# A Mamba scan stage: every fourth unit's input product moved to GpSimd, with its dt, state and sum pipeline rearranged

## The chip, the cores and the metric

One core of a Trainium2 chip. The metric is the device time of the whole program in microseconds, the median of three runs. Engines are named as in the profile: PE (TensorE matmul), PEld (its weight loads), DVE (VectorE), ACT (ScalarE), POOL (GpSimd) and SP (SyncE, which issues most DMAs).

## The reference

A block over x of shape [16, 96, 64, 64], in three parts: a group norm and a Mamba mixer (`L0_conv`), a spectral mixer (`L1_attn`) and a quantized MLP (`L1_ffn`). The change touches only the Mamba mixer. Per image, with 192 inner channels d, 16 states n and 4096 positions t:

```
xm, z = in_proj(conv2d(in_proj(x)))            # u -> two halves
xm    = silu(causal_conv1d(xm))
dt_r, B, C = split(xm @ xp_w, [12, 16, 16])
dt    = softplus(dt_r @ dt_w + dt_b)
h[d,n] = exp(dt[d] * A[d,n]) * h[d,n] + (dt[d] * xm[d]) * B[n]    # over t
y[d]   = sum_n h[d,n] * C[n]
out    = ((y + xm * D) * silu(z)) @ out_w, then a gate and out_proj
```

## The kernel before

The program runs five stages in turn: `group_norm_stage`, `scan_stage`, and three later ones (`spectrum_in_stage`, `spectrum_mix_stage`, `output_stage`). The scan stage is software-pipelined by hand. It makes 64 runs; a run takes 512 positions of two images, so it holds 2 x 192 = 384 channels in three tiles of 128. One `body(r, ...)` per engine writes out, step by step, what that engine does in run r; every engine has 24 steps s = 0..23, and runs 1 to 60 are in a hardware loop of two runs per turn (`all_runs`).

Each step handles one scan unit U: 16 channels times 16 states = 2 halves (j = 0, 1) of 128 partitions x 512 positions.

- SP loads dt, each row copied to 16 partitions, into the ring `dtb` (4 units), three units ahead (`load_dt`, L331; two DMAs of 256 KB a unit).
- ACT computes `da` = exp(dt * A) (L575) into a ring of two units, then keeps the last state of unit U-2 (L560).
- PE spreads dt*x over the 16 states by a selection matmul into PSUM `ps_x` (L445); it may do this for unit U once the scan of U-2 is done.
- DVE multiplies `ps_x` by B in place (L674), then runs the recurrence (`tensor_tensor_scan`, L681) into `h`, a ring of 4.
- POOL multiplies `h` by C into `p`, a ring of 4 (L733); PE sums `p` over the states into `ps_y` at every even step, four units behind.

Around this chain the same steps do the dense work for neighbouring runs: the "conv" and "pre" work of the runs to come (2-D convolution taps, projections `wm`, the 1-D convolution `cdiag`, `xp`, dt, gates) and the "post" work of the run before (`wmo`, `wout`). In "pre", softplus is built as relu(v) + ln(1 + exp(-|v|)) with a correction: ACT makes `ab`, `dt` and `lg`; DVE makes max at s = 11 (L708) and dt*x at s = 19 (L712); POOL does three 1536-wide additions at s = 12, 15 and 16 (L746 to L753). ACT's silu needs another table than Exp, so the trace has table loads (ACT_TABLE_LOAD) in both directions. POOL's gate product `zs` of tile 2 falls into the next run at s = 2; ACT's silu into `xs` at s = 4 waits for it (L602), since `xs` is overwritten.

All engines execute their list in order and meet by semaphores. All DMAs of the stage go through SP's queue.

Of the kernel before, what the change touches and what calls it, by code (L numbers as in the profile page):

```python
# [12 lines left out]
DI = 2 * C  # L13
# [164 lines left out]
NPR = 4  # L178
AHEAD = 3


def scan_stage(nc, xn, w, dt_rows, bc_rows, delta):
# [6 lines left out]
    with ExitStack() as ctx:  # L189
# [7 lines left out]
        win = sb("win", [C, 3, 128])  # L197
        taps = sb("taps", [C, 9, 3, 128])
        wgate = sb("wgate", [C, 3, 128])
# [3 lines left out]
        xpw = sb("xpw", [128, 3, C])  # L203
        dtw = sb("dtw", [C, 3, 128])
# [4 lines left out]
        ident = sb("ident", [128, 128])  # L209
# [5 lines left out]
        dtx = sb("dtx", [128, 2, 3, TC])  # L215
# [8 lines left out]
        xh = sb("xh", [128, 3, TC + 2])  # L224
        ab = sb("ab", [128, 3, TC])
        lg = sb("lg", [128, 3, TC])
        xp = sb("xp", [C, TC])
        hst = sb("hst", [128, 3 * NS])

        da = sb("da", [128, 2, 2, TC])  # L230
        h = sb("h", [128, NH, 2, TC])
        dtb = sb("dtb", [128, NDT, 2, TC])
        p = sb("p", [128, NPR, 2, TC])
# [12 lines left out]
        with nc.Block() as block:  # L246
            @block.sync
            def _(sp):
                todo = [(win, "win"), (wgate, "wgate"), (wm, "wm"), (wmo, "wmo"), (wout, "wout"), (xpw, "xpw"),
                        (dtw, "dtw"), (cols, "cols"), (a_neg, "a_log"), (xsel, "xsel"), (ysel, "ysel"),  # L250
                        (ident, "ident"), (keep, "keep")]
                for tile, name in todo:
                    dims = " ".join("abcd"[:len(tile.shape) - 1])
                    flat = tile[:] if len(tile.shape) == 2 else tile[:].rearrange(f"p {dims} -> p ({dims})")
                    sp.dma_start(flat, w[name]).then_inc(s_w, 16)
                for k in range(3):

                    sp.dma_start(taps[:, :, k, :], w["conv"][k:k + 1].to_broadcast([C, 9, 128])).then_inc(s_w, 16)
                sp.wait_ge(s_w, 16 * 16)

            @block.vector
            def _(dve):
                dve.wait_ge(s_w, 16 * 16)

                for t in range(9):
                    nc.vector.tensor_tensor(taps[:, t, :, :], taps[:, t, :, :], win[:, :, :], ALU.mult)
# [7 lines left out]
            def _(act):  # L274
                act.wait_ge(s_w, 16 * 16)
# [8 lines left out]
        dt_stored = sem("dt_stored")  # L284
        dt_in = [sem(f"dt_in{i}") for i in range(NDT)]
        stored = sem("stored")
# [11 lines left out]
        AC = Steps(sem("act_pre"), "hist xm0 xm1 xm2 xs0 xs1 xs2 ab0 re0 ab1 re1 ab2 re2 "  # L298
                                   "ex zs0 zs1 zs2 gs0 gs1 ln gs2")
        PC = Steps(sem("pe_conv"), "cv0 cv1 cv2")  # L300
        AX = Steps(sem("act_conv"), "xa0 xa1 xa2")
        DV = Steps(sem("dve_pre"), "keep xp m")
        DX = Steps(sem("dve_dtx"), "x")
        PO = Steps(sem("pool_pre"), "e l d")
# [22 lines left out]
        with nc.Block() as block:  # L327

            @block.sync
            def _(sp):  # L330
                def load_dt(V, sv, pv):  # L331
# [3 lines left out]
                    for j in range(2):  # L335
                        row = 32 * (2 * (m % 2) + j) + 8 * (m // 2)
                        sp.dma_start(dtb[:, sv % NDT, j, :],
                                     dt_rows[pv, tile, row:row + 8, :].unsqueeze(1).to_broadcast([8, NS, TC]))\
                            .then_inc(dt_in[sv % NDT], 16)

                def body(r, par, t, k, conv, pre, S, post):
                    i1, q = r + 1, r - 1
                    for s in range(UN):
# [5 lines left out]
                        if S and s + AHEAD < UN:  # L349
                            load_dt(U + AHEAD, s + AHEAD, par)  # L350
                        if pre and s == 8:
                            wait_step(sp, DV, i1, "xp")
                            sp.dma_start(bc_rows[1 - par], xp[0:64, :]).then_inc(bc_stored, 16)
                        if pre and s == 11:

                            wait(sp, u_ready, 2 * UN * (i1 - 1))
                            wait(sp, p_ready, UN * (i1 - 1))
                            wait(sp, bc_stored, 16 * i1 + 16)
                            stand_apart(sp, passed)
                            for b in range(2):  # L360
                                for at, row in ((b_t, 16 * b), (c_t, 32 + 16 * b)):
                                    sp.dma_start(at[:, 1 - par, b, :],
                                                 bc_rows[1 - par, row:row + NS, :].unsqueeze(0).to_broadcast([8, NS, TC]))\
                                        .then_inc(bc_in, 16)
                        if post and s == 10:
# [6 lines left out]
                        if pre and s == 18:  # L372
                            wait_step(sp, PO, i1, "d")
                            sp.dma_start(dt_rows[1 - par].rearrange("t p c -> p t c"), dt_[:, :, :]).then_inc(dt_stored, 16)
                        if pre and s + AHEAD >= UN:
                            if s + AHEAD == UN:
                                wait(sp, dt_stored, 16 * i1 + 16)
# [8 lines left out]
            def _(pe):  # L386
# [3 lines left out]
                CONV_AT = [0, 0, 2, 5, 9, 12, 15, 18, 22, 26, 30, 33, 36]  # L390

                def conv_product(par, n):
# [5 lines left out]
                    if tile < 2:  # L398
                        out, weights = (bank_b, bank_a)[tile], taps[:, tap, 0, :]
                    else:  # L400
                        out, weights = bank_b[64 * b:64 * b + 64], taps[:, tap, 1, 0:64]
# [24 lines left out]
                def gate(out, par, tile):  # L426
                    win_ = xin[:, par, :, :].rearrange("c b (h w) -> c b h w", w=W + 2)
                    if tile < 2:
                        return mm(out, wgate[:, 0, :], win_[:, tile, 1:1 + ROWS, 1:1 + W], True, True)
                    mm(out[0:64], wgate[:, 1, 0:64], win_[:, 0, 1:1 + ROWS, 1:1 + W], True, True)  # L430
                    return mm(out[64:128], wgate[:, 2, 64:128], win_[:, 1, 1:1 + ROWS, 1:1 + W], True, True)

                def body(r, par, t, k, conv, pre, S, post):
                    i1, q, nx = r + 1, r - 1, 1 - par
                    for s in range(UN):
                        U = r * UN + s
                        if S:
                            tile, m = s // 8, s % 8
                            if s == 0:
                                wait_step(pe, DX, r, "x")  # L440

                            wait(pe, h_ready, U - 1)
                            for j in range(2):
                                row = 32 * (2 * (m % 2) + j)
                                ins = mm(ps_x[:, s % 2, j, :], xsel[row:row + 32, m // 2, :],  # L445
                                         dtx[row:row + 32, par, tile, :], True, True)
                            ins.then_inc(x_ready, 1)
                        if s % 2 == 0 and ((S and s >= 4) or (post and s < 4)):

                            late = s < 4  # L450
                            rr, pv, sv = (r - 1, 1 - par, s + UN - 4) if late else (r, par, s - 4)
# [13 lines left out]
                            wait(pe, p_ready, U - 2)  # L465
# [4 lines left out]
                        if pre:  # L470
# [6 lines left out]
                            if s == 3:  # L477
                                wait_step(pe, AC, i1, "xm1")
                                conv1d(bank_b, 0)
                                wait_step(pe, AC, i1, "xm2")  # L480
                                conv1d(bank_a, 1)
                            if s == 4:
# [4 lines left out]
                        if post and s == 5:  # L487
# [7 lines left out]
                        if pre and s == 6:  # L495
                            wait_step(pe, AC, i1, "xs2")
                            for n in T:
                                ins = mm(bank_a[0:C, :], xpw[:, n, :], xs[:, nx, n, :], n == 0, n == 2)
                            ins.then_inc(PE.sem, 1)
                        if post and s == 6:  # L500
                            wait_step(pe, DVQ, q, "yg0")
                            mix2(bank_b, wmo, zs[:, nx]).then_inc(PEQ.sem, 1)
                        if post and s in (7, 8):
                            n = s - 7
# [7 lines left out]
                        if pre:  # L512
                            if s == 7:
                                wait_step(pe, DV, i1, "xp")
                                mm(bank_a, dtw[:, 0, :], xp[:, :], True, True).then_inc(PE.sem, 1)
                            if s == 8:
                                if post:
                                    wait_step(pe, DVQ, q, "yg2")
                                mm(bank_b, dtw[:, 1, :], xp[:, :], True, True).then_inc(PE.sem, 1)
                                wait_step(pe, AC, i1, "re0")  # L520
                                mm(bank_a, dtw[:, 2, :], xp[:, :], True, True).then_inc(PE.sem, 1)
                            if s == 9:
                                wait_step(pe, AC, i1, "re1")
                                wait_step(pe, AC, i1, "re2")
                                mix01((bank_b, bank_a), wm[:, 1], xa, PE).then_inc(PE.sem, 1)
                            if s == 11:
# [3 lines left out]
                                gate(bank_a, nx, 0).then_inc(PE.sem, 1)  # L530
                                if S:
# [3 lines left out]
                            if s == 13:  # L535
                                wait_step(pe, AC, i1, "gs1")
                                gate(ps_y[:, par, :], nx, 2).then_inc(PE.sem, 1)
                        if conv and s >= 12:
                            if s == 12:
                                pe.wait_ge(xin_in[k], t * 16 + 16)  # L540
                            for n in range(CONV_AT[s - 12], CONV_AT[s - 11]):
# [12 lines left out]
            def _(act):  # L554
                ZG_AT = {10: (0, 1), 12: (2, 3, 4), 16: (5,)}
                XA_AT = (16, 19)
# [9 lines left out]
                def body(r, par, t, k, conv, pre, S, post):  # L566
                    i1, q, nx = r + 1, r - 1, 1 - par
                    for s in range(UN):
                        U = r * UN + s
                        if S:  # L570
                            wait(act, dt_in[s % NDT], (r * (UN // NDT) + s // NDT) * 32 + 32)

                            wait(act, h_ready, U - 1)
                            for j in range(2):
                                ins = nc.scalar.activation(da[:, s % 2, j, :], dtb[:, s % NDT, j, :], ACT.Exp,  # L575
                                                           scale=a_neg[:, 2 * s + j:2 * s + j + 1])
                            ins.then_inc(da_ready, 1)
                            if s >= 2:
                                keep_states(s - 2, par)
                            elif not (isinstance(r, int) and r == 0):  # L580
                                keep_states(UN + s - 2, 1 - par)
                        if pre:
# [5 lines left out]
                            if s in (1, 2):  # L588
                                if s == 1:
                                    wait_step(act, DV, i1, "keep")  # L590
                                    wait_step(act, PE, i1 - 1, "c2")
# [1133 lines left out]
```

## Time and profile before

| what | value |
|---|---|
| median of 3 runs | 9342.61 us (9333.47 to 9343.38) |
| profiled execution, its time | 9342.01 us |
| its span, first to last instruction | 9340.3 us |
| busy over the span | PE 92%, DVE 84%, ACT 62%, POOL 59% |
| scan stage in the span | about 199 to 7011 us |
| mean granted TensorE clock | 0.968 of full |

Busy time counts an engine from the start to the end of its instructions; PE's ends are modelled. Idle time is put down to the engine or DMA whose semaphore came last. In the views below "<-" in brackets names what ended an idle time.

### The profile page before, as it was taken

To read this page: it belongs to the slowest core of one execution; us is meant where nothing else is said; L and a number is where in the kernel's file an instruction comes from. 1 tells how busy PE (TensorE), PEld (TensorE's weight loads), DVE (VectorE), ACT (ScalarE), POOL (GpSimd) and SP (SyncE) were. 2 spreads that over 40 slices of the span, in tenths; PEclk is the share of its full clock that TensorE was granted. 3 is DMA by queue.
4 is the path that set the end of the run, shared out by engine and by line. 5 is a ranking of instruction groups with operands and counts; after the bars stand their busy time and mean duration, and the time that the engine had idled before them with its cause. 6 is when DMAs were issued, how large, how long until landed. Compare 5 with 4: busy or idle time off the path is not lost. (4 is left out here: it accounts for less than half of the span.)

```text
span 9340.3 us, 119914 instructions
## 1 busy us (share of the span) xinstructions
PE 8565.4 (92%) x31456; PEld 3075.6 (33%) x31456; DVE 7836.0 (84%) x10019; ACT 5816.2 (62%) x9630; POOL 5548.0 (59%) x2593
## 2 busy tenths in 40 slices
PE   0999999999999999999999999999987979979998
PEld 0222222222222222222222222222223545545554
DVE  5588989888899988888889888888995757758888
ACT  0566666666666666666666666666654645546666
POOL 0467666766677666766677666766674533333333
PEclk9999999999999999999999999999978989999999
DMA  9344444444444444444444444444446875555553
GB/s 264 110 149 148 151 146 148 147 152 144 142 149 153 152 142 153 147 149 143 147 150 152 144 143 151 147 148 142 148 148 145 196 188 150 151 135 126 135 135 88
DMA packets 736741, 1391.47 MB, mean 149 GB/s; under 512 B 40929, under 2 KB 209121, under 8 KB 725698
## 3 DMA queue, kind: packets, MB, share of 16 engines
q1 hardware_dynamic: 715586, 1279.72, 45.4%
q10 hardware_dynamic: 18944, 82.78, 2.4%
q0 software_dynamic: 1792, 25.17, 0.7%
q14 instruction: 373, 3.06, 0.1%
q8 instruction: 46, 0.75, 0.0%
HBM read 1145.35 MB, written 242.16 MB: 149 GB/s over the span
## 5 line engine op out<-in xcount | busy, mean ns | idle before, releaser
L721 POOL TENSOR_TENSOR p<-h,c_t 128x1024 f32<-128x1024 f32 x1536 | 3745.5, 2443 | 2092.8 <-DVE h L681 2083.6
L681 DVE TENSOR_TENSOR_SCAN h<-da,hst,ps_x 128x512 f32<-128x512 f32 x3072 | 3753.7, 1264 | 193.4 <-ACT da L575 182.6
L575 ACT ACTIVATE da<-dtb,a_neg 128x512 f32<-128x512 f32 x3072 | 2045.0, 714 | 1046.3 <-DVE h L681 930.6
L674 DVE TENSOR_TENSOR ps_x<-ps_x,b_t 128x512 f32<-128x512 f32 x3072 | 1975.7, 689 | 422.8 <-PE ps_x L388 418.5
L388 PE MATMUL ps_x<-dtx,xsel 32*128 32x512 f32 x6144 | 1767.0, 652 | 146.9 <-DVE h L681 146.7
L388 PE MATMUL ps_pp<-xin,taps 96*128 96x512 f32 (+1 forms) x4608 | 1708.7, 609 | 39.7 <-DMA xin<-xn_chunks 39.7
L388 PEld LDWEIGHTS ps_pp<-xin,taps 96*128 96x128 f32 (+1 forms) x4608 | 559.4, 162 | 1153.5 <-issue 1067.2
L388 PEld LDWEIGHTS ps_x<-dtx,xsel 32*128 32x128 f32 x6144 | 465.9, 185 | 1399.9 <-DVE h L681 825.5
L388 PE MATMUL ps_pp<-xa,wm 128*128 128x512 f32 (+3 forms) x2048 | 748.2, 680 | 120.7 <-ACT xa L564 53.3
L388 PE MATMUL ps_y<-p,ysel 128*32 128x512 f32 x6144 | 834.7, 616 | 6.4 <-POOL p L721 6.4
L575 ACT ACT_TABLE_LOAD x441 | 565.8, 1283 | 26.1 <-DMA dtb<-dt_rows 14.2
L564 ACT ACT_TABLE_LOAD x380 | 487.5, 1283 | 117.2 <-POOL zs L721 104.1
L1195 POOL TENSOR_TENSOR b_u<-b_u,b_coef 128x384 f32<-128x384 f32 x264 | 264.1, 1000 | 478.0 <-DVE b_u L1171 478.0
L1339 POOL TENSOR_TENSOR b_out<-b_t,b_o 96x512 f32<-96x512 f32 x128 | 179.8, 1407 | 517.1 <-DVE b_o L1491 353.4
L617 ACT ACTIVATE ab<-ps_pp,cols 128x512 f32<-128x512 f32 x192 | 132.1, 688 | 559.8 <-PE ps_pp L388 559.8
L560 ACT ACTIVATE hst<-h,keepcol 128x2 f32<-128x2 f32 x1534 | 434.6, 283 | 0.0
L882 POOL TENSOR_TENSOR b_sum<-b_xt,b_dl 96x512 f32<-96x512 f32 x128 | 286.0, 2235 | 249.4 <-PE b_ps_c L975 214.1
L388 PEld LDWEIGHTS ps_pp<-xa,wm 128*128 128x128 f32 (+3 forms) x2048 | 202.3, 177 | 654.1 <-issue 354.9
L721 POOL TENSOR_TENSOR dtx<-ab,dtx 128x1536 f32<-128x1536 f32 x64 | 222.1, 3470 | 280.7 <-DVE dtx L708 280.7
L1109 ACT ACTIVATE b_q<-b_q 128x384 f32<-128x384 f32 x264 | 138.1, 523 | 369.6 <-DVE b_q L1180 369.6
L388 PE MATMUL ps_pp<-xh,cdiag 128*128 128x512 f32 x768 | 346.9, 601 | 0.0
L1171 DVE TENSOR_TENSOR b_u<-b_ps_r,b_coef 128x384 f32<-128x384 f32 x264 | 147.3, 558 | 207.9 <-PE b_ps_i L1143 207.9
(148 smaller groups left out, 11390.3 us busy)
## 6 DMA issues: line engine op xcount, KB each, us to landing
dtb<-dt_rows SPq DMA_DIRECT2D x3072, 256.0 KB
dt_rows<-dt SPq DMA_DIRECT2D x64, 768.0 KB, 3.8
b_xt<-in_x SPq DMA_DIRECT2D x32, 1536.0 KB, 12.8
b_dl<-delta_chunks SPq DMA_DIRECT2D x32, 1536.0 KB, 17.4
spectrum<-b_fa SPq DMA_DIRECT2D x128, 384.0 KB, 6.0
b_at<-spectrum SPq DMA_DIRECT2D x64, 768.0 KB, 8.9
spectrum_back<-b_dt ACTq DMA_DIRECT2D x32, 1536.0 KB, 5.1
b_dd<-spectrum_back SPq DMA_DIRECT2D x64, 768.0 KB, 13.9
```

The lines of the kernel that those rows point to most:

```text
L388: return nc.tensor.matmul(out, lhsT, rhs, start=start, stop=stop)
L560: nc.scalar.mul(hst[:, 2 * sv:2 * sv + 2], h[:, sv % NH, :, TC - 1], keepcol[:, 1 - pv, :])\
L564: return nc.scalar.activation(out, in_, ACT.Silu, bias=bias)
L575: ins = nc.scalar.activation(da[:, s % 2, j, :], dtb[:, s % NDT, j, :], ACT.Exp, scale=a_neg[:, 2 * s + j:2 * s + j + 1])
L674: nc.vector.tensor_tensor(bu[:, j, :], bu[:, j, :], b_t[:, par, b, :], ALU.mult)\
L681: ins = nc.vector.tensor_tensor_scan(h[:, s % NH, j, :], da[:, s % 2, j, :], bu[:, j, :], hst[:, 2 * s + j:2 * s + j + 1], ALU.mult, ALU.add)
L721: return nc.gpsimd.tensor_tensor(out, a, b, op)
L882: nc.gpsimd.tensor_tensor(ts[:, k % 2, :].rearrange("c (a n) -> c a n", a=NJ), tokens, change, ALU.add)\
L1109: nc.scalar.activation(Q[:, m, :], Q[:, m, :], ACT.Relu)
L1171: nc.vector.tensor_tensor(U[:, m, :], ps_r[:, m, 0:N2], c1, ALU.mult).then_inc(u_done, 1)
L1195: nc.gpsimd.tensor_tensor(U[:, m, :], U[:, m, :], c3, ALU.add).then_inc(biased, 1)
L1339: nc.gpsimd.tensor_tensor(of_chunk(ot[:, :], k % NCH), by_n2(t1[:, k % 8, :]), by_n2(o16[:, k % 2, :]), ALU.add).then_inc(finished, 1)
```

## The change

- Units with s % 4 == 3 (6 of 24, `by_pool`) no longer use PE's selection matmul or DVE's product. dt*x is stored to DRAM (`dx_rows`) as dt is, SP loads it spread over the states into the ring `dxb` (2 units, `load_dx`), and POOL multiplies it by B in two 512-wide halves, one at step s-3 and one at s-2. For these units ACT writes exp(dt * A) into the `ps_x` slot that PE would have used, and the scan reads decay from PSUM and input from SBUF.
- `da` becomes a ring of 3 and `p` one of 6. PE's sums over the states move to odd steps, five units behind.
- dt of a unit is loaded by one 512 KB DMA (4 KB rows) instead of two of 256 KB (2 KB rows); B and C by two DMAs instead of four. dt and dt*x are stored tile by tile.
- Softplus' additions on POOL and the product dt*x on DVE are done per tile (512 wide) at different steps, the last dt*x in the next run (s = 1).
- `xp` uses 4 matmuls of 64 columns instead of 3 of 96, dt 4 of 32 rows instead of 3 of 96; the copy of `xp` goes from DVE to ACT.
- Most "pre" and "post" steps come one step later; the two 1-D convolutions of s = 3 are at s = 3 and 4. After each group of silu, ACT loads the table that holds Exp and Ln at once.
- The weights `win`, `wgate`, `taps` lose their doubled columns (192 instead of 384).

```diff
-NPR = 4
+NPR = 6
+NDX = 2
+NDA = 3
+UD, UP = 18, 6
+def by_pool(s):
+    return s % 4 == 3
...
# SP
-                    for j in range(2):
-                        row = 32 * (2 * (m % 2) + j) + 8 * (m // 2)
-                        sp.dma_start(dtb[:, sv % NDT, j, :],
-                                     dt_rows[pv, tile, row:row + 8, :].unsqueeze(1).to_broadcast([8, NS, TC]))
+                    sp.dma_start(dtb[:, sv % NDT, :, :].rearrange("p j c -> p (j c)"), spread(dt_rows, pv, tile, m))
+                def load_dx(V, sv, pv, i):
+                    tile, m, slot = sv // 8, sv % 8, sv // 4 % NDX
+                    wait(sp, h_ready, V - 7)
+                    wait(sp, dx_stored[tile], i * 16 + 16)
+                    sp.dma_start(dxb[:, slot, :, :].rearrange("p j c -> p (j c)"), spread(dx_rows, pv, tile, m))
+                def spread(rows, pv, tile, m):
+                    at = rows[pv, tile, 8 * (m // 2):8 * (m // 2) + 8, 2 * (m % 2):2 * (m % 2) + 2, :]
+                    return at.rearrange("r j c -> r (j c)").unsqueeze(1).to_broadcast([8, NS, 2 * TC])
+                def store_dt(i, pv, tile):
+                    wait_step(sp, PO, i, f"d{tile}")
+                    sp.dma_start(dt_rows[pv, tile].rearrange("r g c -> g r c"), dt_[:, tile, :])
...
# PE
+                            if not by_pool(s):
+                                wait(pe, h_ready, U - 1)
...
-                        if s % 2 == 0 and ((S and s >= 4) or (post and s < 4)):
+                        if s % 2 == 1 and ((S and s >= 5) or (post and s < 5)):
...
# ACT
-                            wait(act, h_ready, U - 1)
+                            wait(act, h_ready, U - 1 if by_pool(s) else U - (NDA - 1))
+                                at = ps_x[:, s % 2, j, :] if by_pool(s) else da[:, s % NDA, j, :]
...
+                            nc.scalar.preload_act_table_set("natural_log_exp_and_others")
...
# DVE
+                            if by_pool(s):
+                                decay, bu = px, dxb[:, slot, :, :]
+                                wait(dve, u_pool, 2 * (r * UP + (s // 4 + 1)))
...
+                        for tile, at, mine, i, pv in ((0, 17, pre, i1, nx), (1, 22, pre, i1, nx), (2, 1, S, r, par)):
+                                nc.vector.tensor_tensor(dtx[:, tile, :], dt_[:, tile, :], xs[:, pv, tile, :], ALU.mult)
...
# POOL
+                            for j in range(2):
+                                if by_pool(s + 3 - j):
+                                    tt(dxb[:, slot, j, :], dxb[:, slot, j, :], b_t[:, par, b, :], ALU.mult)
...
-                        for tile, at, mine in ((0, 10, S), (1, 18, S), (2, 2, post)):
+                        for tile, at, mine in ((0, 11, S), (1, 2, post), (2, 3, post)):
...
+                            for tile in {10: (0,), 14: (1,), 18: (2,)}.get(s, ()):   # e; l at 14, 18, 22; d at 15, 19, 23
```

## Rows read from the trace of the kernel before

**Rows 1.** Busy time by stretch (busy us, instructions; clock, DMA share, GB/s)
```profile
425.00:6925.00 6500.00, 6221.15 (x22118) 1829.92 (x22116) 5798.24 (x6569) 4313.58 (x6936) 4483.24 (x1860) 0.98 0.44 148
```

**Rows 2.** DVE timeline: the first instruction of runs 1 and 62
```profile
419.24 0.13 DVE L665 COPY keepcol<-keep 128x1 f32 x1
...
6820.99 0.13 DVE L665 COPY keepcol<-keep 128x1 f32<-128x1 f32 x1
```

**Rows 3.** DVE groups, 425 to 6925 us: busy, mean ns, idle before
```profile
L681 DVE TENSOR_TENSOR_SCAN h<-da,hst,ps_x 128x512 f32<-128x512 f32 x2976 | 3636.4, 1264 | 191.9 <-ACT da L575 181.2 <-ACT hst L560 0.9
L674 DVE TENSOR_TENSOR ps_x<-ps_x,b_t 128x512 f32<-128x512 f32 x2974 | 1912.9, 689 | 401.8 <-PE ps_x L388 397.5
...
L712 DVE TENSOR_TENSOR dtx<-dt,xs 128x1536 f32<-128x1536 f32 x62 | 115.1, 1857 | 0.0
...
L703 DVE COPY xp<-ps_pp 96x512 f32<-96x512 f32 x62 | 42.0, 677 | 0.0
```

**Rows 4.** Waits of all engines, 425 to 6925 us: total, times, longest
```profile
DVE ps_x L674 <- PE ps_x L388: 397.5, 428, 2.3
DVE h L681 <- ACT da L575: 181.2, 193, 1.1
...
ACT L564 <- POOL zs L721: 104.1, 60, 2.2
DVE keepcol L665 <- issue: 95.0, 29, 4.3
...
ACT da L575 <- DMA dtb<-dt_rows: 33.5, 26, 4.3
```

**Rows 5.** PE groups, 425 to 6925 us
```profile
L388 PE MATMUL ps_x<-dtx,xsel 32*128 32x512 f32 x5952 | 1698.5, 647 | 129.8 <-DVE h L681 129.8
...
L388 PE MATMUL ps_pp<-xp,dtw 96*128 96x512 f32 x372 | 180.1, 592 | 0.0
...
L388 PE MATMUL ps_pp<-xs,xpw 128*96 128x512 f32 x372 | 174.6, 605 | 0.0
```

**Rows 6.** PE and DVE timeline inside one run: start, length, idle before
```profile
3052.07 5.42 PE L388 MATMUL ps_pp<-xh,cdiag 128*128 128x512 f32 x12
...
3058.59 1.30 DVE L674 TENSOR_TENSOR ps_x<-ps_x,b_t 128x512 f32<-128x512 f32 x2 [0.87 <-PE ps_x L388]
```

**Rows 7.** POOL groups, 425 to 6925 us
```profile
L721 POOL TENSOR_TENSOR p<-h,c_t 128x1024 f32<-128x1024 f32 x1488 | 3630.3, 2444 | 2017.2 <-DVE h L681 2008.1 <-PE ps_y L388 3.2
L721 POOL TENSOR_TENSOR zs<-xs,zs 128x512 f32<-128x512 f32 x186 | 238.2, 1280 | 0.0
L721 POOL TENSOR_TENSOR dtx<-ab,dtx 128x1536 f32<-128x1536 f32 x62 | 215.2, 3471 | 0.0
```

**Rows 8.** DVE and POOL timeline, where L712 meets POOL's work, twice
```profile
3129.12 1.73 DVE L712 TENSOR_TENSOR dtx<-dt,xs 128x1536 f32<-128x1536 f32 x1
...
3129.29 3.79 POOL L721 TENSOR_TENSOR p<-h,c_t 128x1024 f32<-128x1024 f32 x1 [0.35 <-DVE h L681]
...
6904.39 3.04 DVE L712 TENSOR_TENSOR dtx<-dt,xs 128x1536 f32<-128x1536 f32 x1
...
6905.76 2.79 POOL L721 TENSOR_TENSOR zs<-xs,zs 128x512 f32<-128x512 f32 x1
```

**Rows 9.** DMA, 3040 to 3120 us in 40 slices: share (tenths), GB/s
```profile
DMA  5555555555100255551015018555555555555442
GB/s 161 161 164 180 196 195 197 197 197 196 64 0 0 84 167 190 196 178 37 0 50 198 14 60 238 176 203 201 197 195 196 197 196 195 196 192 197 174 178 101
```

**Rows 10.** DMA, 3380 to 3460 us, the same lines
```profile
GB/s 133 138 151 158 170 14 65 140 57 70 226 175 153 144 141 140 146 140 141 144 142 139 147 140 142 144 142 140 219 264 178 189 172 194 197 212 222 190 185 160
```

**Rows 11.** DMA issues, 425 to 6925 us: number, KB each
```profile
dtb<-dt_rows SPq DMA_DIRECT2D x2976, 256.0 KB
```

**Rows 12.** DMA rate, 7700 to 7800 us in 40 slices (a later stage)
```profile
GB/s 0 0 82 247 221 79 236 393 7 0 25 238 219 151 99 452 79 0 0 71 248 223 94 236 393 3 0 28 221 216 171 79 467 84 7 0 217 216 195 0
```

**Rows 13.** DVE timeline at the scan stage's setup
```profile
223.29 4.30 DVE L266 TENSOR_TENSOR taps<-taps,win 96x384 f32<-96x384 f32 x9 [24.59 <-DMA taps<-in_conv]
```

More of the change, by code:

```diff
@@ new lines, in body @@
+                        if pre and s == 9:
+                            wait_step(sp, AC, i1, "xp")
+                            for b in range(2):
+                                sp.dma_start(bc_rows[1 - par, :, b, :], xp[64 * b:64 * b + 2 * NS, :]).then_inc(bc_stored, 16)
+                        if pre and s == 12:
+                            wait(sp, u_ready, 2 * UD * (i1 - 1))
+                            stand_apart(sp, passed)
+                            wait(sp, u_pool, 2 * UP * (i1 - 1))
+                            stand_apart(sp, passed)
@@ L365, in body @@
-                        if post and s == 10:
+                            wait(sp, bc_stored, 32 * i1 + 32)
+                            stand_apart(sp, passed)
+                            for at, row in ((b_t, 0), (c_t, NS)):
+                                sp.dma_start(at[:, 1 - par, :, :].rearrange("p b c -> p (b c)"),
+                                             bc_rows[1 - par, row:row + NS, :, :].rearrange("n b c -> n (b c)")
+                                             .unsqueeze(0).to_broadcast([8, NS, 2 * TC])).then_inc(bc_in, 16)
@@ L668, in body @@
                             if s == 0:
-                                dve.wait_ge(bc_in, r * 64 + 64)
-                            wait(dve, x_ready, U + 1)
+                                dve.wait_ge(bc_in, r * 32 + 32)
                             b = tile if tile < 2 else s % 2
-                            bu = ps_x[:, s % 2, :, :]
-                            for j in range(2):
+                            done = r * UD + before(s)
+                            px, slot = ps_x[:, s % 2, :, :], s // 4 % NDX
+                            if by_pool(s):
+                                decay, bu = px, dxb[:, slot, :, :]
+                                wait(dve, u_pool, 2 * (r * UP + (s // 4 + 1)))
+                            else:
+                                decay, bu = da[:, s % NDA, :, :], px
+                                wait(dve, x_ready, done + 1)
+                            for j in range(0 if by_pool(s) else 2):
                                 nc.vector.tensor_tensor(bu[:, j, :], bu[:, j, :], b_t[:, par, b, :], ALU.mult)\
@@ L693, in body @@
                         if post:
[L694 removed]
+                            for n in {6: (0, 1), 7: (2,)}.get(s, ()):
                                 wait_step(dve, PEQ, q, f"mo{n}")
```

319 lines of the change are left out of this document (170 added, 149 removed).

## The prediction

> **What bounds the kernel now.** I began with busy time by stretch: 6500 of the 9340.3 us are steady scan runs, at a granted clock of 0.98, that is at the 2.4 GHz level [rows 1]. The first DVE instruction of run 1 and of run 62 lie 6401.75 us apart [rows 2]; over 61 runs that is 104.95 us a run, so the stretch holds 6500 / 104.95 = 61.9 runs. Per run the engines are busy: PE 6221.15 / 61.9 = 100.5 us, DVE 93.6, POOL 72.4, ACT 69.7 [rows 1]. No engine fills the run: PE and DVE hand units to each other and are both within 11%.
>
> The view of waits tells what fills DVE's run. Per run DVE waits 397.5 / 61.9 = 6.4 us for PE's `ps_x`, 2.9 us for ACT's `da`, and 1.5 us at the turn of the hardware loop, where no engine is named [rows 4]. With 93.6 that is 104.4, and 0.5 is in small waits. So a run is DVE's work plus these waits, and PE's list, 6.9 us longer than DVE's, makes most of them. The reader sees one in the timeline: two 1-D convolutions in one step hold PE for 5.42 us, and DVE then waits 0.87 us for the next `ps_x` [rows 6]. POOL mostly waits for DVE: 2017 us before `p` [rows 7].
>
> Then the DMA view, since the change adds loads. With several dt loads queued, the share of the DMA engines stands at five tenths, at 195 to 197 GB/s, slice after slice [rows 9]; in another stretch it stands at 140 to 147 GB/s [rows 10]. A stream with a queue behind it that never passes one half of the engines is at its own limit. It is hidden today: per run 48 dt loads and 4 loads of B and C, 256 KB each, are 13.6 MB, at 197 GB/s 69 us of 105, and ACT's `da` waits for them only 33.5 us in 6500 [rows 4, 11].
>
> **The change, part by part**, as a sum for one run.
>
> DVE's work. 12 of 48 products go; one adds 1912.9 / 2974 = 0.643 us [rows 3]: -7.7. The copy of `xp` leaves: -0.7 [rows 3]. dt*x becomes three 512-wide products, at the 0.68 us of the 512-wide copy at most, for one of 1.86 [rows 3]: +0.2. The scan of a GpSimd unit has, as now, one operand in PSUM and one in SBUF; nearest row 1.264 us [rows 3], so 0. 93.6 - 8.2 = 85.4.
>
> PE. 24 of 96 `ps_x` records go, 1698.5 / 5952 = 0.285 us each: -6.8 [rows 5]. `xp` and dt cost 2.8 and 2.9 us a run now [rows 5]; in narrower pieces at most as much, at least half; I take -1.5. PE's list falls to 92.2, and its excess over DVE stays at 6.8, as before 6.9. So the wait for `ps_x` stays near 6.4, but the 5.42 us step is split and its 0.87 goes [rows 6], and PE's sums get a step more room: 5.3 (bounds 3 and 8).
>
> ACT. The ring of 3 for `da` lets ACT run ahead, but a GpSimd unit's decay still needs the scan of U-2, and for this unit DVE has no product of 1.2 us left to cover it. Three silus come ahead of `da` at s = 6, the big Exp ahead of s = 10, silus with a table load ahead of s = 12 and s = 15, the last one a GpSimd unit. Four places at the mean wait of 181.2 / 193 = 0.94 us [rows 4]: 3.8 (bounds 0 and four times the longest, 1.1, doubled: 9). The writing of decay into PSUM by ACT has no row; it is hidden as long as it costs no more than today's `da`. Moving Exp's table load up behind the silu adds none: they come in pairs now too.
>
> POOL. Added: 12 products at the 1.28 us of `zs`, 15.4; nine additions of 1.28 for three of 3.47, +1.1 [rows 7]. 72.4 + 16.5 = 88.9, under the run, but no longer idle. From the `p` of s = 10 to `zs` of tile 2 in the next run POOL has 18 `p` at 2.44 and 20 small ones at 1.28, 69.5 us; DVE has in that stretch 12 full units of 3.73 us (two scans of 3636.4 / 2976 = 1.222, two products of 0.643), 5 of 2.44 and about 6 us of small work [rows 3], 63 in all, plus waits of about 5. POOL is late by a microsecond or two, and `xs`, which waits for `zs` already [rows 4], and `da` behind it come that much later.
>
> DVE against POOL. L712 took 1.73 us, and POOL's `p` beside it 3.79 for a mean of 2.44; elsewhere L712 found POOL at work and took 3.04, and `zs` after it 2.79 [rows 8]: whoever starts second waits. Three products at s = 17, 22 and 1 now meet a POOL that is nearly always busy: each waits half a `p`, 1.2 us, 3.6 in all. With POOL's lateness 5.6; PE catches up meanwhile, so I take half, 2.8 (bounds 0.4 and 3 x 2.44 + 2 = 9.3).
>
> DMA. Per run 24 dt, 6 dt*x and 2 B/C loads of 512 KB are 16.8 MB, 85 us at 197 GB/s. No row shows 4 KB rows loaded in this way; nearest are the 2 KB rows now and, far off, the big-row stores of a later stage, at up to 467 GB/s over all engines [rows 12], 29 per sixteenth for 24.6. I take 27 GB/s per sixteenth, 78 us, and 1.5 us of late loads (bounds 0, and rival D). dt is loaded three units ahead, some 12 us; that is the cover.
>
> New waits on queues. SP now stands at s = 3, 19 and 23 until POOL has finished a tile of dt, and at s = 0, 5 and 22 for DVE's dt*x; behind it are the dt loads of units three and more steps ahead, so a stop of up to 8 us costs nothing, and more makes `da` late. The dt*x load goes out when the decay of the unit before is done, one unit or two before POOL takes it; if it is late, POOL stands, and behind POOL's product is the `p` that frees `h` for DVE. DVE waits for POOL's product at the scan of that unit; POOL makes it two steps earlier, about 6 us, which is more than POOL's lateness. I price these at nothing beside the 1.5 us; if the cover is gone, six units a run stand and the time is rival C's or D's.
>
> The rule that speaks against this: the Trainium skill, DMA: Bandwidth & Descriptors, section "Why a DMA increments its semaphore by 16 and not by 1", says that a DMA is split over the largest number of engines up to 16 that divides the slowest dimension on both sides, and takes the lowest-numbered ones. The plateau of one half agrees for the dt loads, whose slowest dimension is 8 rows. By it the per-tile stores, with slowest dimension 4, would sit on four engines that also serve the loads; the sum would then be rival D's.
>
> Loop turn 1.5 and small waits 0.5 stay. The sum: 85.4 + 5.3 + 3.8 + 2.8 + 1.5 + 2.0 = 100.8, for 104.95. 64 runs x 4.15 = 266 us. Setup: half the taps; DVE waits 24.59 us for their load and works 4.30 [rows 13], I take 10 us off. The profiled execution took 9342.01 us, 0.6 under the median: 9342 - 276 = 9066 us; I predict 9070.
>
> **Rivals.**
>
> *B: the waits mostly go.* Steps are more even and two rings deeper. With PE 3, ACT 2.9, POOL 1 and no DMA wait: 85.4 + 3 + 2.9 + 1 + 2 = 94.3, so 8650. Against it: PE's 92.2 alone, with the loop turn, are 93.7. Half-way to it is 8850.
>
> *C: GpSimd bounds the run.* 88.9 us of work, and DVE's two-SBUF-operand instructions block it. A blocked 512-wide one took 2.79 [rows 8]. If the 12 new products lose 1.5 each, POOL needs 107 and the run is no faster; if the blocks cost it 12 us, as an upper guess of 13 blocked instructions at 0.9, 101 plus its waits for DVE gives 103 to 104.6, near 9240. If the change does not do what it says, and the table loaded ahead does not serve Exp, ACT loads once more in front of `da` at the four places named; DVE then waits there about twice the 0.94 us, 3.8 more a run, and the time is this one as well.
>
> *D: the DMA engines bound the run, slower.* The loads, laid out as eight rows, fill eight sixteenths of the DMA engines [rows 9]. If the stores of dt and dt*x, laid out as four groups, use only four engines, and these are among the eight of the loads, the four carry: loads 16.8 MB / 8 = 2.10 MB, stores 6 x 262 KB / 4 = 0.39 MB, the rest of some 1 MB / 16 = 0.06. At 24.6 GB/s [rows 9] that is 104 us, at the 17.8 of the slow plateau [rows 10] 143, at 27 GB/s 94. It decides where the mean rate is under 2.55 MB / 104.95 = 24.3. With rows 9 and 10 mixed, 22.5 GB/s: 113.3 us, 64 x 8.4 - 10 = +528, so 9870; at 23.5: 108.5 us, 9560. Against it: larger rows move faster, and loads stop when their ring is full.
>
> **How the numbers follow.** Forecast (99 to 102.5 a run, 8950 to 9175) 0.43; B 0.15; C 0.14; no change 0.05; D 0.23. Measurement tells 0.2% from nothing, about 19 us. Faster 0.72, same 0.05, slower 0.23. The range of 8820 to 9560 leaves out half of B and half of D, 0.19. The forecast's own range is 8950 to 9175.
>
> **What would show it.** Right: DVE's products at 36 a run, DVE near 85 us, POOL near 89, PE near 92; waits of `h` for `da` at s = 6, 10, 12, 15; a DMA share that rises from 0.44 to about 0.55. D: `da` or POOL's product waiting for DMA by several us a run, the share at half or above throughout, DVE's waits moved to ACT. C: DVE waiting for POOL's product, POOL above 95%. Wrong altogether: POOL's 512-wide product far from 1.28, the scan with PSUM decay far from 1.264, or ACT loading tables more than 14 times a run.

## The result, and the profile after

The changed kernel takes 10259.22 us (median), the kernel before 9338.9: a ratio of 1.0995, with a 95% interval of 1.0947 to 1.1043. It is slower by 920 us where I had forecast 9070, and the time lies beyond the range. The profiled execution took 10275.56 us. It went the way of rival D, the one in which the DMA engines set the run, and further than its price.

The first VectorE instruction of runs 1 and 62, as in [rows 2]:

```profile
415.22 0.13 DVE L732 COPY keepcol<-keep 128x1 f32 x1
...
7714.86 0.13 DVE L732 COPY keepcol<-keep 128x1 f32<-128x1 f32 x1
```

That is 7299.64 / 61 = 119.67 us a run for 104.95, and 64 x 14.72 = 942 us, the whole loss. Busy time in the steady runs, beside [rows 1]:

```profile
425.00:7800.00 7375.00, 6286.03 (x20832) 1754.64 (x20828) 5415.97 (x5862) 4351.74 (x6980) 5257.90 (x2961) 0.89 0.50 162
```

The stretch holds 7375 / 119.67 = 61.6 runs. VectorE's work fell as forecast in direction, from 93.6 to 87.9 us a run; GpSimd's is 85.3 and TensorE's 102.0, at a lower clock. So no engine's work makes 119.67. The granted clock fell from 0.98 to 0.89, with TensorE busy in 85% of the stretch instead of 96%. The waits, beside [rows 4], say on what the engines stand (total, times, longest):

```profile
POOL dxb L790 <- DMA dxb<-dx_rows: 2018.1, 354, 14.5
ACT da L632 <- DMA dtb<-dt_rows: 1417.7, 398, 9.2
...
DVE h L755 <- POOL dxb L790: 965.8, 232, 8.6
...
DVE h L755 <- ACT da L632: 648.6, 315, 5.5
...
DVE ps_x L747 <- PE ps_x L440: 173.1, 177, 5.6
```

The chain reads from the bottom up. VectorE's scan waits 15.7 us a run for GpSimd's product and 10.5 for `da`; behind both stands a load that has not landed. ACT's wait for its load was 33.5 us in all before; now it is 1417.7. VectorE's wait for TensorE's `ps_x`, the largest before (6.4), has gone to 2.8 us a run: TensorE now has time to spare. The groups, beside [rows 3, 7]:

```profile
L755 DVE TENSOR_TENSOR_SCAN h<-ps_x,hst,dxb 128x512 f32<-128x512 f32 x740 | 908.2, 1269 | 993.2 <-POOL dxb L790 965.8 <-ACT hst L616 16.2 <-ACT ps_x L632 10.7
...
L790 POOL TENSOR_TENSOR dxb<-dxb,b_t 128x512 f32<-128x512 f32 x741 | 947.0, 1278 | 2018.3 <-DMA dxb<-dx_rows 2018.1
```

Both prices of the new operations were right: the scan with decay in PSUM takes 1.269 us for the 1.264 taken, GpSimd's product 1.278 for 1.28. What is late is the data. The DMA view of 100 us in 40 slices, beside [rows 9, 10]:

```profile
DMA  1527455555545555555554555555568555543555
GB/s 64 139 68 191 149 151 125 129 125 125 131 120 133 126 126 126 128 131 121 131 128 121 131 123 138 172 159 172 193 211 248 172 206 188 176 195 119 181 162 197
```

The share stands at five tenths with 120 to 133 GB/s for some 40 us, 16 GB/s for each of the eight engines; the plateau of [rows 9] had 195 to 197. Over the stretch the engines moved 162 GB/s, and the load of the image rows, which waits behind the others, landed 14.9 us after its issue for 8.2 before. The page of this kernel, in 40 slices of the span, has a mean share of four or five tenths in every steady slice:

```profile
DMA  8445444454444454554445444444444786546553
```

### The profile page after: what moved, and what is told of

The parts are those of the page before. It is cut to its first block and busy times, and to the rows that moved or that the text cites. A ratio compares the mean times of both kernels' runs of the same rounds, so it can differ in the third digit from the quotient of the medians.

```text
span 10273.9 us, 119949 instructions
## 1 busy us (share of the span) xinstructions
PE 8645.3 (84%) x30176; PEld 2998.0 (29%) x30176; DVE 7469.5 (73%) x9315; ACT 5877.2 (57%) x9705; POOL 6373.2 (62%) x3745
## 5 line engine op out<-in xcount | busy, mean ns | idle before, releaser
L755 DVE TENSOR_TENSOR_SCAN h<-da,hst,ps_x 128x512 f32<-128x512 f32 x2304 | 2816.8, 1264 | 659.0 <-ACT da L632 650.8
L632 ACT ACTIVATE da<-dtb,a_neg 128x512 f32<-128x512 f32 x2304 | 1535.1, 715 | 1588.4 <-DMA dtb<-dt_rows 1469.7
L790 POOL TENSOR_TENSOR dxb<-dxb,b_t 128x512 f32<-128x512 f32 x768 | 982.5, 1279 | 2085.5 <-DMA dxb<-dx_rows 2085.3
L440 PE MATMUL ps_x<-dtx,xsel 32*128 32x512 f32 x4608 | 1499.1, 707 | 838.8 <-DVE h L755 838.4
L440 PE MATMUL ps_pp<-xin,taps 96*128 96x512 f32 (+1 forms) x4608 | 1859.1, 664 | 33.8 <-DMA xin<-xn_chunks 33.8
L755 DVE TENSOR_TENSOR_SCAN h<-ps_x,hst,dxb 128x512 f32<-128x512 f32 x768 | 942.5, 1269 | 1019.7 <-POOL dxb L790 990.7
L747 DVE TENSOR_TENSOR ps_x<-ps_x,b_t 128x512 f32<-128x512 f32 x2304 | 1478.9, 688 | 212.0 <-PE ps_x L440 203.5
L632 ACT ACTIVATE ps_x<-dtb,a_neg 128x512 f32<-128x512 f32 x768 | 497.0, 679 | 365.6 <-DMA dtb<-dt_rows 195.1
L440 PE MATMUL ps_pp<-zs,wmo 128*64 128x512 f32 (+3 forms) x768 | 324.2, 689 | 168.7 <-ACT xs L620 165.1
L790 POOL TENSOR_TENSOR ab<-ab,xh 128x512 f32<-128x512 f32 x192 | 232.1, 1209 | 276.8 <-DVE xh L775 276.8
## 6 DMA issues: line engine op xcount, KB each, us to landing
b_dl<-delta_chunks SPq DMA_DIRECT2D x32, 1536.0 KB, 17.6
```

Source lines behind the costliest of these rows:

```text
L440: return nc.tensor.matmul(out, lhsT, rhs, start=start, stop=stop)
L632: ins = nc.scalar.activation(at, dtb[:, s % NDT, j, :], ACT.Exp, scale=a_neg[:, 2 * s + j:2 * s + j + 1])
L747: nc.vector.tensor_tensor(bu[:, j, :], bu[:, j, :], b_t[:, par, b, :], ALU.mult)\
L755: ins = nc.vector.tensor_tensor_scan(h[:, s % NH, j, :], decay[:, j, :], bu[:, j, :], hst[:, 2 * s + j:2 * s + j + 1], ALU.mult, ALU.add)
L790: return nc.gpsimd.tensor_tensor(out, a, b, op)
```

## The experiments

Theory: the eight engines that carry the loads set the run, because of bytes or of a low rate. Rivals: the order of SP's queue; GpSimd's work and its lock on VectorE's operands.

**Loads over 16 engines.** The scan's partitions are numbered state by state, so that a load's slowest dimension is the 16 states; the constants that select rows follow.

```diff
-    return at.rearrange("r j c -> r (j c)").unsqueeze(1).to_broadcast([8, NS, 2 * TC])
+    return at.rearrange("r j c -> r (j c)").unsqueeze(0).to_broadcast([NS, 8, 2 * TC])
...
-    .unsqueeze(0).to_broadcast([8, NS, 2 * TC])).then_inc(bc_in, 16)
+    .unsqueeze(1).to_broadcast([NS, 8, 2 * TC])).then_inc(bc_in, 16)
...
-    xsel[8 * q + d::32, q, NS * d:NS * d + NS] = 1
+    xsel[8 * q + d::32, q, d::8] = 1
```

> The kernel after, with the partitions of the scan numbered state by state instead of channel by channel, so that the slowest dimension of every load of delta, of the product delta times x, and of B and C counts 16 rows instead of 8; bytes, issues, queue order, vector work and GpSimd work stay. If the DMA engines bind (the after-kernel's stretch of runs shows them at share 0.50 and 162 GB/s, with 2 of 3680 slices idle), the loads' 16.8 MB a run lie on twice as many engines, 1.05 MB each instead of 2.10, the two GpSimd and ScalarE waits for loads (2018 and 1418 us) nearly vanish, and the time is 9000 to 9300 us. If the order in SP's queue or a late issue is the cause, the loads land as late as now and the time stays at 10200 to 10300 us. If GpSimd's work or its lock on VectorE's inputs is the cause, also 10200 to 10300 us, with the wait for dxb from GpSimd still near 966 us.

Measured: 9158.22 us, a ratio of 0.9818 (0.9802 to 0.9834). This one edit takes off 1101 us, and the same change is now 1.8% faster than the kernel before. The DMA view, and the one wait for a load that is left:

```profile
DMA  0526899999789977967468994648002899721999
GB/s 0 165 44 143 285 264 243 234 241 246 182 224 244 236 193 184 282 185 218 125 206 213 297 272 121 174 125 244 34 0 111 238 306 254 194 102 56 254 244 236
```

```profile
POOL dxb L790 <- DMA dxb<-dx_rows: 271.6, 203, 4.1
```

The share goes to nine tenths and back to zero: the loads run on all engines and are done before the next ones are due. Queue order, issues and GpSimd's work are untouched by the edit, so both rivals fall as the cause of these 1101 us. The Trainium skill's rule, cited in the prediction, is borne out: eight rows gave five tenths, sixteen give nine. A surprise is in the rate: 234 to 264 GB/s in most slices where the share is nine, 15 to 16.5 GB/s an engine, less than the 24.6 of [rows 9]. The edit also changes the order in which a load names its rows: eight different rows, sixteen times over, where each row had stood sixteen times before the next. No run separates that order from the number of engines.

**Stores over 16 engines**, loads as changed:

```diff
-    sp.dma_start(dt_rows[pv, tile].rearrange("r g c -> g r c"), dt_[:, tile, :]).then_inc(dt_stored[tile], 16)
+    for g in range(4):
+        sp.dma_start(dt_rows[pv, tile, :, g, :], dt_[32 * g:32 * g + 32, tile, :]).then_inc(dt_stored[tile], 16)
```

> The kernel after, with each store of delta's and of the product's rows issued as four transfers of 32 rows instead of one whose slowest dimension counts 4; the loads stay as they are. If the four engines that carry the stores beside the loads bind, each run's busiest engines carry about 2.25 MB instead of 2.55, a run falls from 119.7 to about 106 us and the time to about 9400 us. If the eight engines of the loads are the whole of it, the stores' share is small and the time falls by 100 to 300 us. If the queue's order is the cause, 28 more issues a run on SP make it no better: 10250 to 10400 us.

Measured: 9914.38 us (ratio 1.0641, 1.0596 to 1.0686). Between the two first expectations: with the loads still on eight engines, the stores' place on four of these cost 345 us, though the edit adds issues to SP. Slices of the steady runs with a share of two and 90 to 115 GB/s, as four engines alone would give, are 113 of 2920 in the kernel after and 12 of 2600 here.

**Both edits:**

> Both edits: loads with 16 rows in the slowest dimension and stores as four transfers of 32 rows. If the DMA engines bind, no engine carries more than about 1.3 MB a run, some 50 us at 25 GB/s, loads are never late, and the time is that of the forecast's sum, 8900 to 9200 us, at or a little below the run with the loads alone. If queue order or GpSimd is the cause, 10200 to 10400 us.

Measured: 9142.47 us (0.9793, 0.9768 to 0.9819). With the loads spread, the stores hardly matter (16 us, and the intervals overlap).

**The kernel before, with 16-row loads:**

> The kernel before, with the same renumbering of the scan's partitions (loads of delta, B and C with 16 rows in the slowest dimension). The forecast took late loads there as 1.5 us of a run's 105. If that was right, the time falls by about 100 us at most, to 9240 to 9340 us; if the eight engines already cost more than that, by 150 to 400 us, and the kernel before was partly bound by them too; if the engines never mattered, it stays at 9340 us within 20.

Measured: 9222.95 us (0.9885, 0.9869 to 0.9902), 105 us less than the kernel before beside it (9327.58), a little below the first range. So the eight engines cost the kernel before something already, which the forecast had taken as hidden.

**The changed kernel without its product on GpSimd** (`by_pool` returns False, no dt*x rows):

> The kernel after (loads with 8 rows in the slowest dimension, as changed) without its fourth units: every unit's product by B is VectorE's again, and the stores and loads of delta times x are gone, 3.1 MB of loads and 0.8 MB of stores a run; the single 512 KB load per unit of delta, the softplus by tiles, the later state sums and the rings stay. If the bytes on the busy engines made the loss, their 2.55 MB a run come down to about 1.7 loaded and 0.2 to 0.3 stored, and the time is 9250 to 9500 us, near the kernel before. If the 4 KB rows as such are slow (plateaus at share 0.50 with 123 to 137 GB/s where the kernel before has 195), it stays well above, 9600 us or more, though the product's bytes are gone. If GpSimd's product made the loss by itself, 9250 to 9350 us too; the run with 16 rows already speaks against that one.

Measured: 9494.16 us (1.0157, 1.0121 to 1.0194), at the upper end of the first range. Neither clean case: the product with its bytes is worth 765 us, yet with no more bytes than before the kernel is still 163 us slower than before. Two things could cost it. The 4 KB rows: of the 2.5 us slices of the steady runs with a share of five, 660 of 1456 are under 145 GB/s, though the product's loads are gone. And the stores of dt: the kernel before made them with 128 rows in the slowest dimension, this one with 4. This run doesn't part the two; those with 2 KB rows below price each, with the product in.

**The same without the product, engines free:**

> The same without the fourth units, but on loads with 16 rows and stores as four transfers. It prices GpSimd's share with the engines free: the run with both layout edits takes 102.1 us a run (DVE starts 415.66 and 6641.64, 61 runs apart), and the kernel before with 16-row loads 102.9. If taking 12 products of 0.69 us off VectorE is worth what the forecast took (7.7 us a run), this run is 300 to 500 us slower than the one with both edits, 9450 to 9650 us. If the gain of the product is eaten by its lock on VectorE (dt times x takes 2.41 us in place of 0.66 there, 5.2 us a run) and by the lower granted clock (0.94 against 0.98), the difference is under 150 us, 9050 to 9290 us.

Measured: 9218.89 us (0.9869, 0.9841 to 0.9898). With free engines the product on GpSimd brings 9218.89 - 9142.47 = 76 us, 1.2 us a run, where 7.7 us of VectorE's work went. Most of these 7.7 VectorE loses again, in dt*x:

```profile
L774 DVE TENSOR_TENSOR dtx<-dt,xs 128x512 f32<-128x512 f32 x186 | 124.1, 667 | 0.0
```

```profile
L783 DVE TENSOR_TENSOR dtx<-dt,xs 128x512 f32<-128x512 f32 x182 | 440.8, 2422 | 0.0
```

The first is this run, where GpSimd is busy 70% of the time, the second the run with both edits, where it is busy 85%: 0.667 against 2.422 us, three times a run, 5.3 us. Whether this is what holds the run is tested below ("A faster version"), and it is not.

**2 KB rows on eight engines.** Each load of the changed kernel is two transfers again:

```diff
-    sp.dma_start(dtb[:, sv % NDT, :, :].rearrange("p j c -> p (j c)"), spread(dt_rows, pv, tile, m))\
+    for j in range(2):
+        sp.dma_start(dtb[:, sv % NDT, j, :], spread(dt_rows, pv, tile, m, j))\
```

> The kernel after, with 8 rows in the slowest dimension, but each load as two transfers of 256 KB with 2 KB rows, as in the kernel before; bytes, engines and work stay, SP issues 30 more transfers a run, and the product is still GpSimd's. If the bytes on eight engines are the cause, the time stays within 2 per cent of the after kernel, 10050 to 10450 us (26.1 GB/s an engine at best with 4 KB rows, 24.6 with 2 KB). If long rows make the slow plateaus, these are gone or shorter and the time falls to 9500 to 9900 us.

Measured: 9537.58 us (1.0222, 1.0205 to 1.0239): 722 us less at the same bytes, engines and work, with more issues. The second case holds, against my own leaning: with the long rows the slow plateaus go (the edit halves the transfers too). The DMA view has the share of the kernel after and another rate:

```profile
DMA  4585534454454444344565342655555555555555
GB/s 182 179 262 168 200 136 154 177 170 181 161 182 165 146 173 165 144 153 156 180 227 202 132 156 73 155 184 204 203 203 203 203 200 202 202 200 202 202 202 197
```

A plateau at 200 to 204 GB/s; those at 120 to 133 are gone. Over all steady runs, 13 of the 1448 slices with share five are under 145 GB/s, against 639 of 1849 in the kernel after. What remains over the kernel before is 206 us, and the waits for loads are still there:

```profile
POOL dxb L793 <- DMA dxb<-dx_rows: 1224.6, 318, 8.5
...
ACT da L635 <- DMA dtb<-dt_rows: 657.3, 330, 6.6
```

**2 KB rows and spread stores, eight engines:**

> The kernel after on its eight engines, with 2 KB rows and with the stores as four transfers of 32 rows. With 2 KB rows alone it took 9538 us, with slices at share 0.4 to 0.5 nearly throughout, and 0.25 where the stores run on four engines. If the bytes of the eight engines are what is left, taking the stores' share off the busy four (0.39 of 2.55 MB) lets a run fall by up to 8 us, to 9050 to 9350 us: equal to the kernel before or a little below. If the stores on four engines cost nothing of their own, it stays at 9480 to 9580 us.

Measured: 9422.84 us (1.0085, 1.0068 to 1.0102), between the two expected times. The stores' four engines cost 115 us here. The eight engines are still 280 us worse than sixteen (9142.47, there with 4 KB rows).

**Why 4 KB rows were slow: two tries.** The DRAM buffers have two halves, one for even and one for odd runs (`pv`); two runs, a turn of the hardware loop, make a pair. First, the two halves exchanged (`rows[1 - pv, ...]` for `rows[pv, ...]` throughout).

> The kernel after with the two halves of the delta and product buffers in DRAM exchanged (the rows of even runs where those of odd runs were); nothing else. In the kernel after the slow plateaus (123 to 137 GB/s at share 0.50) come once in two runs, between about 60 and 115 us of a pair of runs of 239 us counted from 415.22 us. If they hang on the address of the rows read, they move by one run, to about 180 to 235 us of the pair; if they hang on the order of work in the pair, they stay at 60 to 115 us. The time stays at 10200 to 10350 us in either case.

One time, 10193.94 us, just under the range. In this trace runs 1 and 62 start at 408.30 and 7626.9 us, 118.3 us a run, so a pair of 236.7. The pair that starts at 2775 us, seen from 2915 us on:

```profile
DMA  3555342245555215375545555555555555555555
GB/s 143 165 188 202 148 195 110 103 161 161 188 218 213 107 26 147 92 188 159 144 128 133 129 131 129 133 129 133 131 131 133 131 131 131 131 131 131 130 172 175
```

The plateau at 128 to 133 GB/s is at 2965 to 3010 us, 190 to 235 us into the pair; in the strip of the kernel after above, whose pair starts at 2808.6 us, it was at 46 to 91 us. Over all pairs of the steady stretch, 414 of the 639 slices with share five and under 145 GB/s lie at 60 to 110 us after, and 366 of 491 at 160 to 220 here. So, in the one trace of this run, most of the slowness went with the address. Second, the rows 10 KB apart instead of 8:

```diff
-    dt_rows = nc.dram_tensor("dt_rows", (2, 3, 32, 4, TC), F32, kind="Internal").ap()
+    dt_rows = nc.dram_tensor("dt_rows", (2, 3, 32, 5, TC), F32, kind="Internal").ap()
```

> The kernel after with the rows of delta and of the product 10 KB apart in DRAM instead of 8 KB (a fifth, unused tile in each group); every load still has 8 rows of 4 KB on eight engines. If the slow plateaus of 123 to 137 GB/s come from the 8 KB spacing of the eight rows that are read together, they vanish as they did with 2 KB rows, and the time falls to 9400 to 9650 us. If 4 KB rows are slow at some addresses whatever their spacing, the slow stretches stay, perhaps elsewhere in the pair of runs, and the time is 10100 to 10350 us.

Measured: 9803.5 us (1.0509, 1.0492 to 1.0527), between the two: 456 us come back, for the 722 of 2 KB rows, with rows still 4 KB; 181 of 1598 slices are left under 145 GB/s. The placing of the rows thus makes the larger part. The padding changes spacing and addresses together, and no run separates the two. Rows of 2 KB are no sure cure either: the kernel before, whose rows lie 2 KB apart, has 96 of 1389 slices under 145 GB/s, [rows 10] among them. The Trainium skill's page "DMA: Bandwidth & Descriptors", in "Latency and other measured facts", tells of rows at a large power-of-two pitch that slow copies, and of a few KiB of padding as the remedy, with its mechanism marked as inferred; its pitches begin at 512 KiB. Here the pitch was 8 KB, and 2 KB of padding helped in part. Why some addresses are slow stays open.

**A faster version.** First, dt*x moved to GpSimd, on the run with both edits:

```diff
-    nc.vector.tensor_tensor(dtx[:, tile, :], dt_[:, tile, :], xs[:, pv, tile, :],
-                            ALU.mult).then_inc(DX.sem, 1)
...
+    tt(dtx[:, tile, :], dt_[:, tile, :], xs[:, pv, tile, :], ALU.mult).then_inc(DX.sem, 1)
```

> Both layout edits, and the three products of delta and x that VectorE still makes each run moved to GpSimd, one step after each tile's delta. VectorE loses three instructions of 2.41 us (0.66 us when nothing holds them up), GpSimd gains three of about 1.24 us. If the lock by GpSimd's two-input products is what is left of the loss, and VectorE sets the pace, a run falls by 3 to 7 us, to 95 to 99 us, and the time to 8700 to 8950 us. If TensorE (94 us a run at clock 0.94) or GpSimd (85 us a run before this) sets it by now, the time stays at 9080 to 9200 us.

Measured: 9107.04 us (0.9762, 0.9743 to 0.9781): 35 us, where up to 440 had been expected of the lock. VectorE loses 440.8 / 60.9 = 7.2 us of work a run, but a run falls only from 102.1 to 101.2:

```profile
425.00:6580.00 6155.00, 5734.90 (x20555) 1632.42 (x20555) 5163.10 (x5597) 4257.58 (x6872) 5411.06 (x3102) 0.96 0.75 192
```

TensorE is busy 94.3 us of 101.2, VectorE 84.9, GpSimd 89.0: VectorE's work is no longer what counts, and the time it is spared becomes waiting. That TensorE now sets the run is likely by its share and not shown: no run shortens its work. With 2 KB rows too:

> The fastest run so far (both layout edits, delta times x on GpSimd, 9107 us), with each load as two transfers of 256 KB with 2 KB rows. The kernel after lost 740 us of its 920 through 4 KB rows on eight engines (10259 against 9538 us). On 16 engines the full plateaus are 240 to 250 GB/s in the runs with 2 KB and with 4 KB rows alike, the loads are hardly late (under 0.1 us a unit) and TensorE sets the pace. So the time should stay within 1 per cent, 9030 to 9180 us; if long rows cost there too, it falls below 9000 us; if the 30 more issues a run matter on SP, it rises above 9180 us.

Measured: 9078.15 us (0.972, 0.9704 to 0.9737), the fastest of all, 1181 us below the kernel after:

```profile
425.00:6925.00 6500.00, 5999.70 (x21641) 1741.44 (x21642) 5413.73 (x5900) 4446.73 (x7198) 5654.57 (x3233) 0.95 0.65 191
```

The share is 0.65 at 191 GB/s, where the kernel after had 0.50 at 162: more engines, and time to spare on each. On sixteen engines the row length was worth 29 us. The engines still feel it: with 4 KB rows they were busy 0.75 of the time for the same traffic (the line before), which makes, as an estimate, 16.0 GB/s an engine while busy, for 18.4 here.

## Why the prediction was wrong

**The step that failed is the DMA term**: 27 GB/s per sixteenth, 78 us hidden under a run, and 1.5 us of late loads. In its place the loads set the run: 119.67 us, 17.6 more than the 102.07 of the run with both edits, and VectorE's scan waits 26.2 us a run for GpSimd's product and `da`, where 5.6 are left in that run. Two things in the term were wrong.

The rate. I had no row for 4 KB rows loaded in this way, and took it from a later stage's stores [rows 12], upwards from 24.6. The traces show 26 at best and 16 in long stretches; 162 GB/s at a share of 0.50 are 20.3 for a busy engine. Going back to 2 KB rows, alone, gives 722 us; a spacing of 10 KB gives 456. That longer rows could be slower was in none of my cases: rival D's "larger rows move faster" pointed the wrong way. The row that could have warned me was shown: [rows 10], a plateau at 140 to 147 with the very same loads as [rows 9]. I mixed it in as a mean, and didn't ask what made it.

The engines. The sum divided the loads over eight engines and left out the stores on four of them, which the rule and rival D had put there: 2.55 MB a run. At the measured run that is 2.55 / 119.67 = 21.3 GB/s, under D's deciding 24.3. D's price, 113.3 us at 22.5 GB/s, was 6.4 us short, for the rate alone. Its mechanism is shown by both spreading edits (1101 us for the loads, 345 for the stores). The two causes overlap and don't add: free engines take away most of what slow rows cost.

**The rest of the sum** can be read from the run with both edits, where loads are seldom late (415.66 to 6641.64 us over 61 runs: 102.07 us a run; the stretch holds 60.9):

```profile
425.00:6640.00 6215.00, 5798.58 (x20592) 1646.62 (x20590) 5578.50 (x5784) 4269.79 (x6887) 5256.18 (x2922) 0.95 0.73 190
```

```profile
DVE h L757 <- ACT da L634: 256.2, 181, 2.0
DVE ps_x L749 <- PE ps_x L442: 251.2, 368, 5.6
...
POOL dxb L792 <- DMA dxb<-dx_rows: 171.4, 180, 2.2
...
DVE h L757 <- ACT ps_x L634: 84.1, 57, 1.5
```

- VectorE's work, 85.4: busy 91.6, of which 5.3 is lock, so 86.3. The rest is mostly the subtraction of softplus, 1.73 us for 0.94; it now writes another tile (`xh`), which I had not priced. Why that is slower was not tried.
- TensorE's waits, 5.3: 251.2 / 60.9 = 4.1. TensorE's list, 92.2: 95.2, at a clock of 0.95 for 0.98.
- ACT's waits, 3.8: (256.2 + 84.1) / 60.9 = 5.6.
- Lock and lateness, 2.8: the lock alone 5.3. The mechanism of [rows 8] was right; each product lost 1.75 us and not half a `p`, 1.2. But it hardly counted: without this lock (the run with dt*x on GpSimd) a run is 0.9 us shorter, with more work on GpSimd. In the kernel after it is small (1.02 us a product), as GpSimd stands waiting for loads there.
- The loop turn and small waits, 2.0: 0.4 at the turn.

VectorE's 91.6 and these waits make 101.7, for 100.8 forecast and 102.07 measured; 9142.47 us lies in the forecast's own range of 8950 to 9175. That is partly luck: the terms missed by 0.9 to 2.5 us each, in both directions, and 105 us of the gain is what 16-row loads give the kernel before too. With these loads on both sides the change is worth 9222.95 - 9142.47 = 80 us, not 276. The kernel before with 16-row loads takes 102.86 us a run (422.86 to 6697.52 us over 61 runs; the stretch holds 60.9):

```profile
425.00:6690.00 6265.00, 6050.10 (x21810) 1784.68 (x21810) 5687.84 (x6455) 4244.75 (x6823) 4407.45 (x1828) 1.00 0.57 151
```

From there VectorE's work falls by 1.8 us a run (93.4 to 91.6) for the 8.2 forecast, since the lock and the subtraction take most of it back, and TensorE's by 4.1 (99.3 to 95.2) for 8.3, with the granted clock at 0.95 instead of 1.00. So these two terms were too large as well, and the DMA term decided the time on eight engines. Rival C (GpSimd) fell: 85.3 us a run, and its waits were for data. B fell: TensorE's work alone, 95.2 and 94.3 us, fills B's run of 94.3, and taking 7.2 us more off VectorE gave 0.9. That SP's new waits cost little by themselves is shown too: they stay in every 16-row run, and in the one with both edits ACT no longer waits for a load and GpSimd 2.8 us a run.

What stays open: why rows at some addresses move at 16 GB/s an engine, and why sixteen engines read at 15 to 18 each where eight read at 25.

## What to carry to other kernels

Before adding traffic, work out the load of the busiest DMA engine, not the mean: the slowest dimension of each transfer told on how many engines it sat (8 rows gave a share of five tenths, 16 gave nine), and one reordering of the partitions was worth 1101 us here. The plateau of the share at one half was a limit already reached, and a plateau at two rates with loads of the same kind is a question about addresses; answer it before making rows longer. When a side effect is repaired, repair it in the kernel before too: with 16-row loads in both, the change brought 80 us. When a work item is taken off one engine, ask which engine is next: 7.2 us off VectorE gave 0.9 us once TensorE was busy 94 of 101.

## What the hardware showed that I had not expected

- 4 KB rows, 8 KB apart, on eight engines: 120 to 133 GB/s in stretches that went with the DRAM address; 2 KB rows of the same buffer 200 to 204. On sixteen engines the difference was 29 us in 9107.
- Sixteen engines reading 4 KB rows gave mostly 234 to 264 GB/s where the share was nine (median 247 over the steady runs), eight reading 2 KB rows 200 to 204: twice the engines, a fifth more. Sixteen with 2 KB rows, in the fastest run, gave a median of 281.
- A 512-wide VectorE product of two SBUF operands took 0.667 us in a run where GpSimd was busy 70% of the time, and 2.422 us on average where it was busy 85%.
